# Graph layers on one NeuronCore: which engine makes the one-hot rows of the last part of the first segment sum

## The chip, the cores and the metric

The kernel runs on one core of a Trainium2 chip, as one launch. The metric is the device time in microseconds (us), the median over several runs; the same kernel is run with a profile once as well. TensorE is named PE in the rows (PEld is its loading of weights), VectorE is DVE, ScalarE is ACT, GpSimd is POOL, and SyncE, which issues most DMAs, is SP.

## What is computed

Two graph layers over 3125 nodes of 128 features and 53125 edges that are sorted by their target node `dst`. The change touches only a sum in the first layer:

```python
def _L0_gnn_ref(x, edge_index, W, b):
    row, col = (edge_index[0], edge_index[1])      # src, dst
    agg = jax.ops.segment_sum(x[col], row, num_segments=n)
    deg = jax.ops.segment_sum(jnp.ones((row.shape[0],)), row, num_segments=n)
    agg = agg / (deg[:, None] + 1e-06)
    h = jnp.concatenate([x, agg], axis=1)
    return jax.nn.relu(h @ W + b)
```

For each node, the features x[dst] of all edges that leave it are summed. Then x plus this result is normalized over its features, an attention layer over the same edges follows (scores, a softmax for each target node, a weighted sum), and a second normalization. The edge features are summed by `dst` on the way, for the attention layer's loops.

## The kernel before

`layer0` makes the sum in two passes that overlap. The edges lie in tiles of 125; a block is four tiles (U = 4), and there are 114 blocks (NB). The steps j of one unrolled loop are the same on all engines, and each engine goes through its own instructions in the order in which they stand, so that the order is written out by hand.

*First pass, steps 0 to 113.* ScalarE makes one-hot rows of `dst` (`make_onehot`), TensorE turns them and multiplies them with the node table, which spreads x[dst] to the edges (line 854), ScalarE copies them into `row`, and GpSimd scatters them to `sorted_rows` in HBM, sorted by the tile of 128 nodes in which `src` lies (line 400). Beside that, TensorE sums the edge features in bank `ps_a` and VectorE adds the bank to `attr_sum` (line 635).

*Second pass, the gathers.* The scatter is cut into five parts (NP). As soon as the rows of a part are in HBM, they are loaded back in blocks of four pairs, 27 blocks a part (G2), 135 in all, numbered q = 0 to 134. For a block:

- SP loads the rows into `row_in` (ring of 8 buffers, line 353), up to seven blocks ahead of the sums.
- Four one-hot tiles `onehot_s` (ring of 3 buffers) say which row belongs to which node. VectorE makes each by one instruction (`make_onehot_s`, line 652): column number plus the bucket's offset, compared with the row's `src`.
- TensorE (`sum_src`) clears the block's bank (`clear_window`, line 131) and then does eight matmul instructions for the four tiles (line 823).
- VectorE adds the bank to `src_sum` (`add_src`, line 641).

The code places the addition of block q - 1 on VectorE behind its one-hot rows of block q. Where a block writes is given by tables of numbers that an engine reads into registers (`numbers`, line 89, TENSOR_LOAD in the rows): TensorE reads twelve numbers of `pair_window` and twelve of `pair_offset` ahead of each block whose number divides by three; VectorE reads offsets (`pair_offset`) ahead of its one-hots, and nine numbers of `pair_base` ahead of the addition of blocks 0, 9, 18, ..., 108, 117, 126, behind the one-hots of the block that follows.

*The last part, blocks 108 to 134,* can only begin when all scatters have landed, at step 116, when the first pass has nothing left: one block per step up to step 142. This is the stretch that the change touches. Here the sums go to two banks by turns (`sum_bank`): `ps_g` for even blocks, `ps_a` for odd ones, so that TensorE may sum a block while VectorE adds the one before. And here the two engines take turns with the one-hot rows: `by_scalar` gives ScalarE blocks 109, 111, ..., 133 (FIRST_ODD = 109), VectorE keeps 108, 110, ..., 134. [...] VectorE reads its four offsets afresh for each of its blocks here, and twelve for three blocks in the parts before. After the last addition comes a barrier and the stage `nodes`.

Of the kernel before, what the change touches and what calls it, by code (L numbers as in the profile page):

```python
# [32 lines left out]
P = 128  # L33
BANK = 512
U = 4
B = 6
B2 = 8
# [132 lines left out]
def layer0(nc, g, m, a):  # L170
# [16 lines left out]
    windows = [slice(CR * p, CR * (p + 1) if p < NP - 1 else K) for p in range(NP)]  # L187
    ROWS = NP * T2 * P
    SKIP = 2.0 ** 17
    FIRST_ODD = (NP - 1) * G2 + 1  # L190

    def gathers(s):
        return [q for q, at in enumerate(when) if at == s]
# [1 line left out]
    with ExitStack() as ctx:  # L195
        def sb(name, shape, dt=F32):
            return ctx.enter_context(nc.sbuf_tensor(name, shape, dt))

        def sem(name):
            return ctx.enter_context(nc.semaphore(name))  # L200

        def psum(name, shape):
# [37 lines left out]
        tile_row = sb("tile_row", [1, K2])  # L240
        tile_low = sb("tile_low", [1, G2])
        place_i = sb("place_i", [TE, 3, K - CR * (NP - 1)], I32)
        shift_s = sb("shift_s", [P, U])
        apart_s = sb("apart_s", [P, U, P])
        place = sb("place", [TE, CR])
        place_t = sb("place_t", [CR, 2, TE])

# [24 lines left out]
        src_in, picks_ready, nodes_found, ends_of_slot, dst_ready = (  # L272
            sem("src_in"), sem("picks_ready"), sem("nodes_found"), sem("ends_of_slot"), sem("dst_ready"))
        numbers_ready = sem("numbers_ready")
        shift_ready, apart_s_ready = sem("shift_s_ready"), sem("apart_s_ready")
        more_ready, first_found, first_copied, ends_found, ends_copied = (
            sem("more_ready"), sem("first_found"), sem("first_copied"), sem("ends_found"), sem("ends_copied"))
        in_bucket_ready, total_found, total_copied, counts_found, start_ready, base_ready = (
# [11 lines left out]
            sem("apart_0_ready"), sem("onehot_ready"), sem("turned"), sem("turned_copied"), sem("spread_done"),  # L290
            sem("row_copied"), sem("meta_ready"))
        attr_summed, attr_added = sem("attr_summed"), sem("attr_added")
        onehot_s_ready, onehot_s_odd, src_summed, src_added = (
            sem("onehot_s_odd"), sem("onehot_s_ready"), sem("src_summed"), sem("src_added"))
        block = ctx.enter_context(nc.Block())
        step = Steps(dve_sem)
        MAIN = (NT - 1) * P
# [6 lines left out]
        def scattered(engine, blocks):  # L304

            for b in range(B):
                n = len(range(b, blocks, B))
                if n:
                    engine.wait_ge(row_out[b], 16 * U * n)

        def by_scalar(q):

            return q >= FIRST_ODD and (q - FIRST_ODD) % 2 == 0

        def sum_bank(q):

# [92 lines left out]
        def _(act):  # L409
# [29 lines left out]
                    turned_copied, 1)  # L439

            act.wait_ge(preset, COUNTED)
            act.activation(shift_s[:, 0:1], m.row_no[:], ACT.Abs).then_inc(shift_ready, 1)
            act.wait_ge(buckets_turned, 1)
            act.copy(bucket_t[:], ps_p[0:TE, 0:CC * CR]).then_inc(buckets_copied, 1)
            copy_totals(0)
# [3 lines left out]
            make_onehot(1)  # L449
            copy_turned(0)  # L450
            act.wait_ge(preset, PRESET)
            def make_onehot_s(q):
                act.wait_ge(row_back[q % B2], 16 * (q // B2 + 1))
                if q >= FIRST_ODD + 2:
                    act.wait_ge(apart_s_ready, U * ((q - FIRST_ODD) // 2))
                for u in range(U):
                    k = q * U + u
                    act.activation(shift_s[:, u:u + 1], row_in[q % B2][:, bass.ds(offsets[q][u], 1), P + 1], ACT.Identity,
                                   bias=m.bucket2[:, k:k + 1], scale=-1.0).then_inc(shift_ready, 1)
                act.wait_ge(shift_ready, 1 + U * ((q - FIRST_ODD) // 2 + 1))  # L460
                if q >= FIRST_ODD + 2:
                    act.wait_ge(onehot_s_odd, (q - FIRST_ODD) // 2)
                for u in range(U):
                    act.activation(apart_s[:, u, :], m.column[:], ACT.Abs, bias=shift_s[:, u:u + 1]).then_inc(
                        apart_s_ready, 1)
                act.wait_ge(apart_s_ready, U * ((q - FIRST_ODD) // 2 + 1))
                act.wait_ge(src_summed, q - RINGS + 1)
                act.activation(onehot_s[q % RINGS][:], apart_s[:], ACT.Relu, bias=1.0, scale=-1.0).then_inc(onehot_s_odd, 1)

            offsets = {}  # L470
            for j in steps:
                if j + 1 < NB:
                    copy_turned(j + 1)
                if j < NB:
                    act.wait_ge(spread_done, j + 1)
                    if j >= B:
                        act.wait_ge(row_out[j % B], 16 * U * (j // B))
                    act.copy(row[j % B][0:TE, :, 0:P], ps_x[0:TE, :].rearrange("p (u d) -> p u d", u=U)).then_inc(  # L478
                        row_copied, 1)
                if j + 2 < NB:  # L480
                    act.wait_ge(dst_ready, min(((j + 2) * U + U - 1) // CR, NP - 1) + 1)
                    make_onehot(j + 2)
                for q in gathers(j):
                    if by_scalar(q):
                        act.wait_ge(pairs_ready, NP)
                        offsets[q] = numbers(nc, act, m.offset2_i, q * U, U, U - 1)
                        make_onehot_s(q)
                if (p := phase_at.get((j, "totals"))) is not None:
                    copy_totals(p)
                if (p := phase_at.get((j, "window"))) is not None:  # L490
                    copy_places(p)
                if j == FIRST_AT + 1:
                    act.wait_ge(first_found, 1)
                    act.copy(m.first[0:TE, :], ps_p[0:TE, 0:K]).then_inc(first_copied, 1)
                for which in range(2):
                    if j == FIRST_AT + 2 + which:
                        act.wait_ge(ends_found, which + 1)
                        act.copy(m.end_rows[:, which, :], ps_p[0:4, 0:K]).then_inc(ends_copied, 1)

        @block.vector  # L500
        def _(dve):
# [156 lines left out]
            for j in steps:  # L658
# [7 lines left out]
                        bases = {j - 1 + k: v for k, v in enumerate(found)}  # L666
                    add_attr(j - 1, bases[j - 1])
                for q in gathers(j):
                    if not by_scalar(q):
                        if q % 3 == 0 or q >= FIRST_ODD:  # L670
                            n = 1 if q >= FIRST_ODD - 1 else 3
                            found = numbers(nc, dve, m.offset2_i, q * U, n * U, U - 1)
                            offsets = {q + k: found[k * U:(k + 1) * U] for k in range(n)}
                        make_onehot_s(q)
                    if q:
                        if (q - 1) % 9 == 0:
                            found = numbers(nc, dve, m.base2_i, q - 1, 9, g.NT - 1)
                            bases2 = {q - 1 + k: v for k, v in enumerate(found)}
                        add_src(q - 1, bases2[q - 1])
# [29 lines left out]
        def _(pe):  # L709
# [102 lines left out]
            def sum_src(q, places, tiles):  # L812
                bank = sum_bank(q)
                pe.wait_ge(src_added, q + 1 if q <= (NP - 1) * G2 else q)
                if bank is ps_a:
                    pe.wait_ge(attr_added, NB + 1)
                clear_window(pe, m, bank, P + 1)
                if by_scalar(q):
                    pe.wait_ge(onehot_s_odd, (q - FIRST_ODD) // 2 + 1)
                else:  # L820
                    pe.wait_ge(onehot_s_ready, U * (q + 1 - max(q - FIRST_ODD + 1, 0) // 2))
                for u in range(U):
                    mm = pe.matmul(bank[:, bass.ds(places[u], 1), 0:P + 1], onehot_s[q % RINGS][:, u, :],  # L823
                                   row_in[q % B2][:, bass.ds(tiles[u], 1), 0:P + 1], start=False, stop=(u == U - 1),
                                   skip_group_check=True)
                mm.then_inc(src_summed, 1)
# [873 lines left out]
```

## Time and profile before

| What | us |
|---|---|
| median of 3 runs | 1605.3 |
| lowest and highest of the 3 | 1601.24 and 1611.48 |
| the profiled execution's own time | 1606.48 |
| its span, first to last instruction | 1604.5 |

The profile is of one execution. Times in its rows are microseconds from the start of the span, if ns is not said. A row of the timeline is a run of equal instructions on one engine: start, length, engine, line, operation, what it writes and reads, how many (x4), and in brackets how long the engine stood idle ahead of it and what ended this. The idle time behind an arrow is inferred from semaphores: "issue" is a wait for nothing that the profile shows. PEclk is the clock granted to TensorE as a share of 2.4 GHz.

### The profile page before, as it was taken

What the parts mean: (1) busy time and instruction counts of PE and PEld (TensorE: products, weight loads), DVE (VectorE), ACT (ScalarE), POOL (GpSimd) and SP (SyncE); (2) the same over time, 40 slices, a digit from 0 to 9 for tenths busy, and PEclk for the clock granted to TensorE, in tenths of its full rate; (3) what the DMA queues carried; (4) which work ended last, traced back from release to release, by engine and by line L of the source; (5) the groups of instructions that cost most, each with busy time, mean ns of one, the idle gap of its engine ahead of it and who ended that gap; (6) DMA issues with size and microseconds to landing.
All of it is one profiled execution on the core that took longest, in us unless ns stands there. A gap on an engine that the chain in (4) does not pass through costs nothing. (4 is left out here: it accounts for less than half of the span.)

```text
span 1604.5 us, 33129 instructions
## 1 busy us (share of the span) xinstructions
PE 1193.2 (74%) x8732; PEld 1067.5 (67%) x8741; DVE 1043.0 (65%) x2389; ACT 815.2 (51%) x2163; POOL 951.3 (59%) x950
## 2 busy tenths in 40 slices
PE   4666677788788777777799678888878888888650
PEld 2555666677677766666676567777877787777640
DVE  6321123565556565555665469888988888888858
ACT  1354445545545445554734566666666566666411
POOL 3366566666666657676000477777777777777501
PEclk9897779999989999999999789999999999999865
DMA  2222224535544445454400343333333333333101
GB/s 67 76 89 82 76 71 146 153 118 151 151 126 148 129 132 156 148 155 127 130 1 26 87 124 102 97 98 100 102 98 97 98 100 99 93 103 90 27 1 40
DMA packets 177436, 160.94 MB, mean 100 GB/s; under 512 B 23337, under 2 KB 145023, under 8 KB 177261
## 3 DMA queue, kind: packets, MB, share of 16 engines
q1 hardware_dynamic: 148076, 100.82, 21.7%
q0 software_dynamic: 29184, 58.01, 12.1%
q8 instruction: 82, 1.34, 0.3%
q14 instruction: 94, 0.76, 0.2%
HBM read 127.10 MB, written 34.39 MB: 101 GB/s over the span
## 5 line engine op out<-in xcount | busy, mean ns | idle before, releaser
L1194 POOL DMA_INDIRECT xl<-xl_rows,src_idx x456 | 465.4, 1021 | 282.6 <-POOLq L937 144.0
L400 POOL DMA_INDIRECT sorted_rows<-row,place_idx x456 | 457.7, 1004 | 285.3 <-issue 234.6
L635 DVE TENSOR_TENSOR attr_sum<-attr_sum,ps_a 128x516 f32 x114 | 78.7, 690 | 224.2 <-PE ps_a L847 221.1
L1470 PE MATMUL ps_cs<-w_e,attr_t 128*125 128x128 f32 x912 | 190.3, 293 | 2.7 <-DVE work_c L1384 2.7
L1471 PE MATMUL ps_cs<-src_sum,onehot_ct 128*125 x912 | 189.0, 292 | 0.0
L809 PE MATMUL ps_t<-ident,onehot 125*128 125x125 f32 x456 | 81.5, 307 | 129.1 <-ACT onehot L432 108.3
L478 ACT COPY row<-ps_x 125x512 f32<-125x512 f32 x114 | 66.7, 585 | 204.9 <-PE ps_x L854 203.5
L641 DVE TENSOR_TENSOR src_sum<-src_sum,ps_g 128x516 f32 x122 | 84.0, 688 | 121.8 <-PE ps_g L823 121.8
L809 PEld LDWEIGHTS ps_t<-ident,onehot 125*128 125x128 f32 x456 | 54.9, 155 | 155.1 <-ACT onehot L432 131.6
L1470 PEld LDWEIGHTS ps_cs<-w_e,attr_t 128*125 128x125 f32 x912 | 151.7, 208 | 3.1 <-issue 2.6
L426 ACT ACTIVATE apart<-column,dst_lo 125x128 f32<-125x128 f32 x456 | 145.5, 392 | 10.6 <-DVEq L577 10.6
L1471 PEld LDWEIGHTS ps_cs<-src_sum,onehot_ct 128*125 128x125 f32 x912 | 150.5, 207 | 0.0
L652 DVE SCALAR_TENSOR_TENSOR onehot_s<-column,pair_bucket,row_in 128x128 f32<-128x128 f32 x488 | 138.6, 345 | 14.5 <-issue 12.6
L1208 ACT ACTIVATE apart<-column,dst_lo 125x128 f32<-125x128 f32 x456 | 145.4, 394 | 4.6 <-PEq L937 4.6
L438 ACT COPY onehot_t<-ps_t 128x500 f32<-128x500 f32 x114 | 65.6, 575 | 161.6 <-PE ps_t L809 161.6
L847 PE MATMUL ps_a<-attr,onehot 125*128 125x129 f32 x912 | 140.9, 304 | 0.0
L1219 ACT COPY attr_t<-ps_ce 128x500 f32<-128x500 f32 x114 | 65.5, 575 | 137.3 <-PE ps_ce L1436 137.3
L1497 PE MATMUL ps_m<-message,onehot_c 125*128 125x136 f32 x912 | 134.3, 293 | 0.0
L823 PE MATMUL ps_g<-row_in,onehot_s 128*128 x976 | 131.7, 278 | 3.0 <-DVE onehot_s L652 3.0
L847 PEld LDWEIGHTS ps_a<-attr,onehot 125*128 125x128 f32 x912 | 131.2, 220 | 2.9
L854 PE MATMUL ps_x<-x_nodes,onehot_t 128*125 x912 | 129.7, 289 | 0.0
L1497 PEld LDWEIGHTS ps_m<-message,onehot_c 125*128 125x128 f32 x912 | 121.4, 200 | 5.7 <-issue 0.2
(322 smaller groups left out, 2396.1 us busy)
## 6 DMA issues: line engine op xcount, KB each, us to landing
row_in<-sorted_rows SPq DMA_DIRECT2D x135, 264.0 KB, 3.2
attr<-in_ea SPq DMA_DIRECT2D x456, 62.5 KB
attr_c<-in_ea SPq DMA_DIRECT2D x456, 62.5 KB
sorted_rows<-row,place_idx POOLq DMA_INDIRECT x456
xl<-xl_rows,src_idx POOLq DMA_INDIRECT x456, 3.5
xl_rows<-x_nodes SPq DMA_DIRECT2D x5, 320.0 KB, 2.5
out<-x SPq DMA_DIRECT2D x4, 320.0 KB
sorted_rows<-x SPq DMA_DIRECT2D x5, 66.0 KB, 2.0
```

The lines of the kernel that those rows point to most:

```text
L400: pool.indirect_dma_start(out=m.sorted_rows.rearrange("p k w -> (p k) w"), out_offset=bass.IndirectOffsetOnAxis(ap=m.place_idx[:, k:k + 1] ...
L426: act.activation(apart[:, u, :], m.column[0:TE, :], ACT.Abs, bias=m.dst_lo[0:TE, j * U + u:j * U + u + 1], scale=-1.0).then_inc(apart_read ...
L652: dve.scalar_tensor_tensor(onehot_s[q % RINGS][:, u, :], m.column[:], m.bucket2[:, k:k + 1], src.broadcast_to([P, P]), ALU.add, ALU.is_equ ...
L809: mm = pe.transpose(ps_t[:, u * TE:(u + 1) * TE], onehot[j % RINGS][:, u, :], m.ident[0:TE, 0:TE])
L823: mm = pe.matmul(bank[:, bass.ds(places[u], 1), 0:P + 1], onehot_s[q % RINGS][:, u, :], row_in[q % B2][:, bass.ds(tiles[u], 1), 0:P + 1], ...
L847: mm = pe.matmul(ps_a[:, bass.ds(places_of[j][u], 1), 0:P + 1], onehot[j % RINGS][:, u, :], attr[j % B][:, u, :], start=False, stop=(u == ...
L854: mm = pe.matmul(ps_x[0:TE, u * P:(u + 1) * P], onehot_t[j % 2][:, u, :], m.x[:, bass.ds(nodes_of[j][u], 1), :], start=True, stop=True)
L1194: pool.indirect_dma_start(out=xl[off % RING][:, u, :], out_offset=None, in_=m.xl_rows, in_offset=bass.IndirectOffsetOnAxis(ap=m.src_idx[:, ...
L1208: act.activation(apart[:, u, :], m.column[0:TE, :], ACT.Abs, bias=m.dst_lo[0:TE, bass.ds(j * U + u, 1)], scale=-1.0).then_inc(apart_ready, 1)
L1470: pe.matmul(out, attr_t[off % 2][:, u, :], m.w_e[:], start=True, stop=False)
L1471: mm = pe.matmul(out, onehot_t[off % 2][:, u, :], m.src_sum[:, bass.ds(numbers_of["node", off][u], 1), 0:P], start=False, stop=True)
L1497: mm = pe.matmul(ps_m[:, bass.ds(numbers_of["window", w][u], 1), 0:W], onehot[w % RING][:, u, :], message[w % 2][:, u, :], start=False, st ...
```

## The change

In the last part VectorE makes the one-hot rows of all 27 blocks, by the code that it uses in the parts before; ScalarE's function, its two buffers and its semaphores are gone. TensorE waits for one count of one-hot tiles instead of two. VectorE reads twelve offsets ahead of each third block in this part too. The diff, without the declarations of semaphores:

```diff
-    FIRST_ODD = (NP - 1) * G2 + 1
...
-        shift_s = sb("shift_s", [P, U])
-        apart_s = sb("apart_s", [P, U, P])
+        early_s = sb("early_s", [P, U])
...
-        def by_scalar(q):
-
-            return q >= FIRST_ODD and (q - FIRST_ODD) % 2 == 0
...
-                for q in gathers(j):
-                    if by_scalar(q):
-                        act.wait_ge(pairs_ready, NP)
-                        offsets[q] = numbers(nc, act, m.offset2_i, q * U, U, U - 1)
-                        make_onehot_s(q)
...
                 for q in gathers(j):
-                    if not by_scalar(q):
-                        if q % 3 == 0 or q >= FIRST_ODD:
-                            n = 1 if q >= FIRST_ODD - 1 else 3
-                            found = numbers(nc, dve, m.offset2_i, q * U, n * U, U - 1)
-                            offsets = {q + k: found[k * U:(k + 1) * U] for k in range(n)}
-                        make_onehot_s(q)
+                    if q % 3 == 0:
+                        found = numbers(nc, dve, m.offset2_i, q * U, 3 * U, U - 1)
+                        offsets = {q + k: found[k * U:(k + 1) * U] for k in range(3)}
+                    make_onehot_s(q)
                     if q:
                         if (q - 1) % 9 == 0:
                             found = numbers(nc, dve, m.base2_i, q - 1, 9, g.NT - 1)
...
-                if by_scalar(q):
-                    pe.wait_ge(onehot_s_odd, (q - FIRST_ODD) // 2 + 1)
-                else:
-                    pe.wait_ge(onehot_s_ready, U * (q + 1 - max(q - FIRST_ODD + 1, 0) // 2))
+                pe.wait_ge(onehot_s_ready, U * (q + 1))
```

How the order on VectorE changes, at blocks 125 to 128. Before, from the last one-hot tile of block 126 (its rows are in `row_in6`) over the additions of 125 (`ps_a`) and 126 (`ps_g`) to the one-hots of 128 (`row_in0`); ISA rows are register instructions, which carry the waits:

```order
L652 SCALAR_TENSOR_TENSOR onehot_s0<-column,pair_bucket,row_in6 128x128
L641 ISA [waits src_added,src_summed]
L641 TENSOR_TENSOR src_sum<-src_sum,ps_a 128x516
L89 TENSOR_LOAD pair_base
L641 ISA [waits src_added,src_summed]
L641 TENSOR_TENSOR src_sum<-src_sum,ps_g 128x516
L89 TENSOR_LOAD pair_offset
L652 ISA [waits src_summed,row_back0]
L652 SCALAR_TENSOR_TENSOR onehot_s2<-column,pair_bucket,row_in0 128x128
```

Now, the same place (line 621 is the former 652, line 610 the former 641); four one-hot tiles of block 127 stand between:

```order
L610 ISA [waits src_added,src_summed]
L610 TENSOR_TENSOR src_sum<-src_sum,ps_a 128x516
L621 ISA [waits src_summed,row_back7]
L621 SCALAR_TENSOR_TENSOR onehot_s1<-column,pair_bucket,row_in7 128x128
...
L621 SCALAR_TENSOR_TENSOR onehot_s1<-column,pair_bucket,row_in7 128x128
L89 TENSOR_LOAD pair_base
L610 ISA [waits src_added,src_summed]
L610 TENSOR_TENSOR src_sum<-src_sum,ps_g 128x516
L621 ISA [waits src_summed,row_back0]
L621 SCALAR_TENSOR_TENSOR onehot_s2<-column,pair_bucket,row_in0 128x128
```

The one-hots of 127 now stand between the additions of 125 and 126, and the read of the base numbers stands behind them; the read of offsets ahead of 128 is gone, since 126 brought those of three blocks.

On ScalarE, the work for one of its blocks (109, whose rows are in `row_in5`), which stood behind the last copies of the first pass, before:

```order
L478 COPY row5<-ps_x 125x4x128 [waits row_out5,spread_done]
L89 TENSOR_LOAD pair_offset [waits pairs_ready]
L458 ISA [waits row_back5]
L458 ACTIVATE shift_s<-row_in5,pair_bucket 128x1
...
L464 ACTIVATE apart_s<-column,shift_s 128x128 [waits shift_s_ready]
L464 ACTIVATE apart_s<-column,shift_s 128x128 x3
L468 ACTIVATE onehot_s1<-apart_s 128x512 [waits src_summed,apart_s_ready]
```

None of these thirteen groups is left: behind that copy comes the barrier to the next stage. TensorE's instructions stand in the same order before and after.

## Rows read from the trace of the kernel before

**Rows 1.** The page, busy time of each engine over the span

```profile
PE 1193.2 (74%) x8732; PEld 1067.5 (67%) x8741; DVE 1043.0 (65%) x2389; ACT 815.2 (51%) x2163; POOL 951.3 (59%) x950
```

**Rows 2.** Busy time by stretch: PE, PEld, DVE, ACT, POOL, then PEclk, DMA share, GB/s

```profile
160.00:211.00 51.00, 35.26 (x183) 33.02 (x183) 8.10 (x17) 20.87 (x51) 28.52 (x29) 0.73 0.24 74
...
594.00:755.00 161.00, 119.65 (x1000) 109.43 (x998) 87.70 (x247) 81.16 (x191) 113.07 (x116) 1.00 0.46 140
...
774.62:778.03 3.41, 3.34 (x16) 3.17 (x17) 1.35 (x4) 1.51 (x6) 0.00 (x0) 0.50 0.26 79
756.60:806.95 50.35, 35.65 (x274) 31.18 (x273) 33.45 (x84) 34.75 (x117) 0.38 (x1) 0.97 0.48 136
```

**Rows 3.** Groups by line, 756.6 to 806.95 us: busy us, mean ns, idle before

```profile
L652 DVE SCALAR_TENSOR_TENSOR onehot_s<-column,pair_bucket,row_in 128x128 f32<-128x128 f32 x56 | 15.9, 346 | 0.9 <-DMA row_in<-sorted_rows 0.9
...
L641 DVE TENSOR_TENSOR src_sum<-src_sum,ps_g 128x516 f32 x15 | 10.4, 692 | 12.4 <-PE ps_g L823 12.4
L641 DVE TENSOR_TENSOR src_sum<-src_sum,ps_a 128x516 f32 x13 | 8.9, 686 | 4.5 <-PE ps_a L823 4.4
```

**Rows 4.** Timeline of one cycle, additions of blocks 120 to 123, then 126

```profile
782.04 0.69 DVE L641 TENSOR_TENSOR src_sum<-src_sum,ps_g 128x516 f32 x1 [0.87 <-PE ps_g L823]
...
782.65 1.14 DVE L652 SCALAR_TENSOR_TENSOR onehot_s<-column,pair_bucket,row_in 128x128 f32<-128x128 f32 x4
...
783.71 0.68 DVE L641 TENSOR_TENSOR src_sum<-src_sum,ps_a 128x516 f32 x1
...
783.96 1.16 PE L823 MATMUL ps_g<-row_in,onehot_s 128*128 x8 [0.74 <-DVE onehot_s L652]
...
785.27 0.69 DVE L641 TENSOR_TENSOR src_sum<-src_sum,ps_g 128x516 f32 x1 [0.88 <-PE ps_g L823]
...
786.36 0.38 PE L131 MATMUL ps_a<-zeros 128*128 128x258 bf16 x2 [1.24 <-DVE src_sum L641]
...
787.84 0.69 DVE L641 TENSOR_TENSOR src_sum<-src_sum,ps_a 128x516 f32 x1 [0.83 <-PE ps_a L823]
...
792.57 0.69 DVE L641 TENSOR_TENSOR src_sum<-src_sum,ps_g 128x516 f32 x1 [1.26 <-PE ps_g L823]
```

**Rows 5.** Timeline: additions of 108, 111, 114, 117, 129, 132, 134; ahead of 117, two more

```profile
759.85 0.69 DVE L641 TENSOR_TENSOR src_sum<-src_sum,ps_g 128x516 f32 x1 [1.50 <-PE ps_g L823]
...
765.65 0.69 DVE L641 TENSOR_TENSOR src_sum<-src_sum,ps_a 128x516 f32 x1 [0.81 <-PE ps_a L823]
...
770.30 0.69 DVE L641 TENSOR_TENSOR src_sum<-src_sum,ps_g 128x516 f32 x1 [1.19 <-PE ps_g L823]
...
774.14 1.14 DVE L652 SCALAR_TENSOR_TENSOR onehot_s<-column,pair_bucket,row_in 128x128 f32<-128x128 f32 x4
...
774.69 0.59 PE L131 MATMUL ps_a<-zeros 128*128 128x258 bf16 x2 [1.32 <-DVE src_sum L641]
...
777.16 0.69 DVE L641 TENSOR_TENSOR src_sum<-src_sum,ps_a 128x516 f32 x1 [1.88 <-PE ps_a L823]
...
798.38 0.69 DVE L641 TENSOR_TENSOR src_sum<-src_sum,ps_a 128x516 f32 x1 [0.84 <-PE ps_a L823]
...
803.03 0.69 DVE L641 TENSOR_TENSOR src_sum<-src_sum,ps_g 128x516 f32 x1 [1.19 <-PE ps_g L823]
...
806.26 0.69 DVE L641 TENSOR_TENSOR src_sum<-src_sum,ps_g 128x516 f32 x1 [0.88 <-PE ps_g L823]
```

**Rows 6.** Reads of tables, line 89, 755 to 807 us: ns minimum, median, maximum

```profile
L89 PEldq TENSOR_LOAD <-pair_window x9: 845/848/869, 756.4 to 799.8; - x9
...
L89 DVEq TENSOR_LOAD <-pair_base x3: 876/2073/2103, 757.3 to 790.2; - x3
```

**Rows 7.** The same line, 774 to 775 us, with its start

```profile
L89 DVEq TENSOR_LOAD <-pair_base x1: 2073/2073/2073, 774.6 to 774.6; - x1
```

**Rows 8.** The same line, 400 to 755 us, where VectorE reads twelve offsets

```profile
L89 DVEq TENSOR_LOAD <-pair_offset x26: 846/857/1059, 399.1 to 747.0; - x26
```

More of the change, by code:

```diff
@@ L274, in layer0 @@
         numbers_ready = sem("numbers_ready")
-        shift_ready, apart_s_ready = sem("shift_s_ready"), sem("apart_s_ready")
+        table_ready = sem("table_ready")
         more_ready, first_found, first_copied, ends_found, ends_copied = (
@@ L292, in layer0 @@
         attr_summed, attr_added = sem("attr_summed"), sem("attr_added")
-        onehot_s_ready, onehot_s_odd, src_summed, src_added = (
-            sem("onehot_s_odd"), sem("onehot_s_ready"), sem("src_summed"), sem("src_added"))
+        onehot_s_ready, src_summed, src_added = sem("onehot_s_ready"), sem("src_summed"), sem("src_added")
         block = ctx.enter_context(nc.Block())
@@ L441, in _ @@
             act.wait_ge(preset, COUNTED)
-            act.activation(shift_s[:, 0:1], m.row_no[:], ACT.Abs).then_inc(shift_ready, 1)
+            act.activation(early_s[:, 0:1], m.row_no[:], ACT.Abs).then_inc(table_ready, 1)
             act.wait_ge(buckets_turned, 1)
@@ L451, in _ @@
             act.wait_ge(preset, PRESET)
[L452 to L470, printed above, removed]
             for j in steps:
```

## The prediction

> **What bounds the kernel now.** I read the page first: over the whole span every engine is idle a fifth of the time or more, TensorE matmuls at 74%, VectorE at 65%, ScalarE at 51% [rows 1]. No share settles a change that touches one stretch, so I went to that stretch, the last part of the first layer. It runs from 756.6 us, when VectorE begins the one-hot rows of block 108, to 806.95 us, when the last addition ends. The windows view gives it 50.35 us: TensorE 35.65 busy, VectorE 33.45, ScalarE 34.75, POOL nothing but 0.38 [rows 2]. Nobody is full there; something alternates. The groups by line say what: VectorE stood 12.4 + 4.5 us ahead of its 28 additions, nearly all of it for TensorE's sums [rows 3]. POOL is idle and no addition waits for a DMA, so rows of memory do not set the pace.
>
> The timeline shows the pace. The additions of blocks 108 to 134 are one chain, each behind the sum of its block: block 108 at 759.85, block 134 at 806.26, so 26 steps in 46.41 us [rows 5]. TensorE reads its place and offset numbers for three blocks at once, ahead of each block whose number divides by three. So I cut the chain into cycles of three, from the addition of one such block to the next [rows 4, 5]:
>
> 108 to 111: 5.80; 111 to 114: 4.65; 114 to 117: 6.86; 117 to 120: 4.88; 120 to 123: 5.80; 123 to 126: 4.73; 126 to 129: 5.81; 129 to 132: 4.65; then 132 to 134: 3.23.
>
> Long and short ones alternate, and the pattern is who made the one-hot rows of the third block of the cycle (110, 113, 116, 119, ...). Where its number is even, VectorE did, and the cycle is long. Where it is odd, ScalarE did, and the cycle is short. Followed through the cycle 120 to 123 [rows 4], with 782.04 as zero: VectorE adds block 120 at 0; starts the one-hots of 122 at 0.61; they end at 1.75 (1.14 long); block 121 is added at 1.67; TensorE starts the matmuls of 122 at 1.92; it clears the bank for 123 only at 4.32, although 123's rows were there; block 123 is added at 5.80. The 2.40 us between 1.92 and 4.32 are the eight matmuls of 122 and two table reads, of which the first kind takes 0.848 us [rows 6]; the second comes right behind. With ScalarE making the third block's rows, they are ready while VectorE still adds, the matmuls begin sooner, and the table reads with them.
>
> **The change part by part.** *ScalarE's part goes.* Thirteen blocks (109, 111, ... 133) of four shifts, four distances and one Relu fall away, nearly all of the 34.75 us that ScalarE is busy there [rows 2]. Its next work is behind the end of the stage, so this gives nothing by itself: 0.
>
> *VectorE makes 13 more blocks*: 52 instructions of 346 ns [rows 3], 18.0 us if each stood alone, but four of them last 1.14 us in the timeline [rows 4], so 14.8 us. I place them in the cycle of 5.80 us. The one-hots of the fourth block (123 in the example; now VectorE's where ScalarE's before) go between the additions of 121 and 122: from 1.67 + 0.61 = 2.28 to 3.42. TensorE needs them behind 4.32, so 0.9 us are left. Those of 124 go between the additions of 122 (3.34 instead of 3.23) and 123: from 3.95 to 5.09, and the addition of 123 comes at 5.80. So 0.7 us are left. Both are covered by TensorE's wait. Were that cover gone, each block would cost VectorE 0.61 + 1.06 = 1.67 us, which is the pace of the second rival.
>
> *The third block is the part with a price.* Four cycles now have VectorE where ScalarE was. I take each at 5.80, as the three undisturbed long cycles have it (5.80, 5.80, 5.81): 111 to 114: +1.15; 117 to 120: +0.92; 123 to 126: +1.07; 129 to 132: +1.15. Together +4.29.
>
> *Numbers read by VectorE.* It now reads twelve offsets each third block instead of four each second one; twelve take 857 ns in the main stage [rows 8], and they stand ahead of the one-hots of 123, 126, ... In the cycle this can push 2.28 to 3.42 back to at most 3.13 to 4.27, still ahead of 4.32: 0, at worst some 0.1 a cycle. The nine base numbers are read three times, in 876, 2073 and 2103 ns [rows 6]. They stand behind the one-hots of 109, 118 and 127 and ahead of the additions of 108, 117 and 126. At 109 the short read hides. At 118 nothing moves: VectorE made 118 before too; the read began at 774.6 [rows 7], 0.5 us behind the start of its one-hots at 774.14, and ended at 776.7, and that cycle already has its 6.86 [rows 5]. At 127 it is new: before, no one-hots stood ahead of it. One-hots at 3.95, read from 4.4 to 6.5, addition some 0.2 later at 6.75 instead of 5.80: +0.95.
>
> *DMA and SP*: the loads of row_in wait for the same sums and go a little later with them; nothing waited for them behind the first blocks. 0. The loop ahead of block 108 issues the same instructions in the same order. 0.
>
> **Sum**: 4.29 + 0.95 = +5.2 us, so the additions end near 811.5. The profiled execution took 1606.48 us (span 1604.5), and would take 1611.7. That execution lies 1.2 us above the median of the three runs, so for the median I take 1605.3 + 5.2 = 1610.5.
>
> **Rivals.** *It costs nothing (1605.3).* VectorE was idle for 16.9 us in the stretch [rows 2] and the 14.8 us added fit. By busy shares alone this is the answer. The Trainium skill says it as a rule (Perfetto Trace Analysis, Optimizing Scalar/DVE Operations): handing work to ScalarE may pay where VectorE is saturated; at 66% it is not, so taking work back would be free. The rows speak against the rule here, since the idle time lies behind the third block's one-hots, not ahead of them; what speaks for it is that my cycle rests on a strict order that TensorE may loosen.
>
> *It becomes faster, at VectorE's pace (1602.3).* If the table reads were not what holds the long cycles, VectorE alone would set 1.67 us a block: 26 x 1.67 = 43.4 instead of 46.4, so -3.0. For it: before, blocks met at two engines whose hand-overs cost waits. Against it: the 2.40 us gap in a cycle in which VectorE had made all that TensorE needed [rows 4].
>
> *The clock falls, and it is clearly slower (1628.5).* Between 774.62 and 778.03 the granted clock was 0.50, the 1.2 GHz level [rows 2]. There, from the clearing of a bank at 774.69 to the addition at 777.16, a sum took 2.47 us [rows 5], against 1.48 at full clock (786.36 to 787.84) [rows 4]: +1.0. Two sums lie on the path of a cycle, so +2.0 a cycle; if all nine cycles ran so, +18, on top of 5.2: 1628.5. It decides beyond 1% from six of nine on. For it: TensorE's busy share falls from 35.65/50.35 = 0.71 to about 35.65/55.6 = 0.64, and between 160 and 211 us, at 35.26/51 = 0.69, the clock averaged 0.73. Against: in 594 to 755, at 119.65/161 = 0.74, it stayed at 1.00 [rows 2], and the longest stand of TensorE hardly grows. The skill's page TensorE: Matmul & The Clock Gate (HAM oscillation) has gaps between groups of matmuls take the clock to half; the one fall here came behind a gap of 1.32 us [rows 5], which goes with it, but other gaps of that kind in the stretch brought none. One or two such falls (3.4 us each; 3.4 of a cycle of 5.8 at +2.0 makes +1.2) are likely, and the run of before had one.
>
> That the change does not do what it says I rule out: the order of the changed program has four one-hot instructions of VectorE for every block of the part.
>
> **How the numbers follow.** A measurement of this kernel tells about 1% (16 us) from no change; single runs differ by 10 us here. Forecast (+2.5 to +9): 0.67. Nothing (-1 to +2.5): 0.17. VectorE's pace: 0.06. Clock: 0.10, of which 0.04 beyond 1%. Faster by over 1% would need 16 us out of a stretch of 50 whose TensorE work alone is 35: 0.01, for drift of the measurement. So faster 0.01, same 0.95, slower 0.04. The range goes from the fast rival, 1602, to the forecast with four cycles at the low clock and some spread, 1619.
>
> **What would show it.** Right: every cycle of three additions in the last part at 5.7 to 5.8 us, two of them (ending at 117 and 126) at 6.7 to 6.9, additions from 759.9 to about 811.5, and VectorE's idle time ahead of additions shrunk from 16.9 to about 7 us. Wrong: cycles near 5.0 (VectorE's pace), short cycles still alternating with long ones, a wait of TensorE for one-hots at every block (my 0.9 and 0.7 us of cover would be gone), or clock windows at 0.50 over most of the stretch.

## The result, and the profile after

Over 20 runs each, the changed kernel took a median of 1612.82 us (1605.53 to 1621.74) and the kernel before 1603.78 us (1596.62 to 1611.48): ratio 1.0051, 95% interval 1.0033 to 1.0069, so +8.2 us with 5.3 to 11.1 around it (the two medians lie 9.0 us apart). It is slower, by less than one per cent. A second comparison on another occasion (run e5 below) gave 1.0027 (1.0008 to 1.0045); the mean of the two, 1.0039, is +6.3 us.

The profiled execution hides this: its span is 1605.4 us against 1604.5. So the span must be cut at the stretch that the change touches. The page's busy times of the kernel after, over the span:

```profile
PE 1190.7 (74%) x8732; PEld 1062.5 (66%) x8741; DVE 1053.7 (66%) x2441; ACT 780.3 (49%) x2046; POOL 949.3 (59%) x950
```

VectorE has 52 instructions more. ScalarE has 117 fewer, which were four shifts, four distances |column - shift| and one Relu(1 - distance) for each of its 13 blocks, and 34.9 us less to do. The windows of the kernel after, for the last part and for three pieces of it (columns as in [rows 2]: PE, PEld, DVE, ACT, POOL, then PEclk):

```profile
759.35:816.73 57.38, 40.46 (x275) 33.92 (x273) 46.53 (x136) 0.00 (x0) 0.41 (x1) 0.91 0.42 120
767.04:770.45 3.41, 3.41 (x18) 3.28 (x17) 1.77 (x7) 0.00 (x0) 0.00 (x0) 0.51 0.28 81
790.93:794.34 3.41, 2.79 (x14) 2.62 (x15) 1.69 (x6) 0.00 (x0) 0.00 (x0) 0.51 0.30 87
804.58:807.99 3.41, 3.41 (x17) 3.23 (x18) 1.70 (x6) 0.00 (x0) 0.00 (x0) 0.51 0.00 0
```

The part took 57.38 us where it took 50.35 [rows 2]: +7.0. VectorE is busy 13.1 us more, and three windows lie at the 1.2 GHz level where there was one. What follows the part took 788.60 us instead of 797.55. It holds no changed instruction; a second execution of the changed kernel took 800.05 there and a second one of the kernel before 798.40, so these differences are from one execution to the next:

```profile
816.80:1605.40 788.60, 603.90 (x4511) 538.25 (x4520) 643.64 (x1324) 437.70 (x1232) 478.36 (x462) 0.90 0.29 80
```

```profile
818.55:1618.60 800.05, 611.74 (x4511) 545.31 (x4520) 644.49 (x1324) 438.02 (x1232) 479.54 (x462) 0.89 0.27 79
```

(The first is the kernel after, the second the same kernel in run e5.) Now the groups by line in the part, kernel after; they answer to [rows 3]:

```profile
L621 DVE SCALAR_TENSOR_TENSOR onehot_s<-column,pair_bucket,row_in 128x128 f32<-128x128 f32 x108 | 30.6, 345 | 2.5 <-issue 0.9 <-DMA row_in<-sorted_rows 0.9 <-PE ps_a L787 0.8
...
L610 DVE TENSOR_TENSOR src_sum<-src_sum,ps_g 128x516 f32 x15 | 10.3, 688 | 3.3 <-PE ps_g L787 3.2
L610 DVE TENSOR_TENSOR src_sum<-src_sum,ps_a 128x516 f32 x13 | 8.9, 687 | 5.9 <-PE ps_a L787 5.9
```

VectorE's idle time ahead of its additions fell from 16.9 to 9.2 us, less than the 14.7 us of one-hots that were put there (30.6 - 15.9): the rest is the longer stretch. One cycle of the kernel after, 117 to 120, in the timeline; it answers to [rows 4]:

```profile
781.20 0.69 DVE L610 TENSOR_TENSOR src_sum<-src_sum,ps_a 128x516 f32 x1 [0.81 <-PE ps_a L787]
...
782.85 0.69 DVE L610 TENSOR_TENSOR src_sum<-src_sum,ps_g 128x516 f32 x1
...
783.11 1.15 PE L787 MATMUL ps_a<-row_in,onehot_s 128*128 x8 [0.77 <-DVE onehot_s L621]
...
784.51 0.68 DVE L610 TENSOR_TENSOR src_sum<-src_sum,ps_a 128x516 f32 x1
785.11 1.13 DVE L621 SCALAR_TENSOR_TENSOR onehot_s<-column,pair_bucket,row_in 128x128 f32<-128x128 f32 x4
...
785.43 0.38 PE L131 MATMUL ps_g<-zeros 128*128 128x258 bf16 x2 [1.17 <-DVE src_sum L610]
...
787.24 0.69 DVE L610 TENSOR_TENSOR src_sum<-src_sum,ps_g 128x516 f32 x1 [1.00 <-PE ps_g L787]
```

Before, this cycle had ScalarE's rows in its third block and took 4.88 us. Now TensorE waits 0.77 us for VectorE's rows of 119, starts their matmuls 1.91 us into the cycle (783.11 - 781.20), and clears the bank for 120 at 4.23. Block 120 is added 1.81 us later, where 1.48 is usual [rows 4]. The whole takes 6.04 us.

The cycles of three additions, by the starts of the additions in the timelines of four executions (us):

| | 108-111 | 111-114 | 114-117 | 117-120 | 120-123 | 123-126 | 126-129 | 129-132 | 132-134 | sum |
|---|---|---|---|---|---|---|---|---|---|---|
| before | 5.80 | 4.65 | 6.86* | 4.88 | 5.80 | 4.73 | 5.81 | 4.65 | 3.23 | 46.4 |
| before again (e9) | 5.83 | 4.77 | 6.79* | 4.99 | 5.80 | 4.79 | 5.86 | 4.64 | 3.23 | 46.7 |
| changed | 6.68* | 5.70 | 6.23 | 6.04 | 6.77* | 6.19 | 6.76* | 5.94 | 3.21 | 53.5 |
| changed again (e5) | 5.76 | 5.69 | 6.80* | 6.06 | 5.79 | 6.20 | 5.80 | 6.51* | 3.21 | 51.8 |

A star marks a cycle that holds more than half of a low window of the clock (3.41 us each); the cycle of 5.94 holds the last third of one. The alternation of long and short is gone: the four short cycles have become long, and the long ones of before are as they were where the clock is full, except that the one from 114 to 117, which met a low window in both profiles of before, took 6.23 without one.

### The profile page after: what moved, and what is told of

Same layout as the page of the kernel before. It is cut to its first block and busy times, and to the rows that moved or that the text cites. A ratio compares the mean times of both kernels' runs of the same rounds, so it can differ in the third digit from the quotient of the medians.

```text
span 1605.4 us, 33022 instructions
## 1 busy us (share of the span) xinstructions
PE 1190.7 (74%) x8732; PEld 1062.5 (66%) x8741; DVE 1053.7 (66%) x2441; ACT 780.3 (49%) x2046; POOL 949.3 (59%) x950
## 5 line engine op out<-in xcount | busy, mean ns | idle before, releaser
L1434 PE MATMUL ps_cs<-w_e,attr_t 128*125 128x128 f32 x912 | 185.1, 286 | 2.3 <-DVE work_c L1348 1.7
L1435 PE MATMUL ps_cs<-src_sum,onehot_ct 128*125 x912 | 184.4, 286 | 0.0
L621 DVE SCALAR_TENSOR_TENSOR onehot_s<-column,pair_bucket,row_in 128x128 f32<-128x128 f32 x540 | 153.3, 345 | 15.7 <-issue 13.1
L1434 PEld LDWEIGHTS ps_cs<-w_e,attr_t 128*125 128x125 f32 x912 | 146.3, 201 | 2.7 <-issue 2.7
L1435 PEld LDWEIGHTS ps_cs<-src_sum,onehot_ct 128*125 128x125 f32 x912 | 145.8, 201 | 0.0
```

The source lines that it names most:

```text
L621: dve.scalar_tensor_tensor(onehot_s[q % RINGS][:, u, :], m.column[:], m.bucket2[:, k:k + 1], src.broadcast_to([P, P]), ALU.add, ALU.is_equ ...
L1434: pe.matmul(out, attr_t[off % 2][:, u, :], m.w_e[:], start=True, stop=False)
L1435: mm = pe.matmul(out, onehot_t[off % 2][:, u, :], m.src_sum[:, bass.ds(numbers_of["node", off][u], 1), 0:P], start=False, stop=True)
```

## The experiments

All runs are compared with the kernel before on the same chip. e1 to e4, e5 to e8 and e9 to e11 are three occasions, each with its own runs of the kernel before; "part" is the time from the addition of block 108 to that of 134 in the run's one profile.

| Run | ratio | 95% interval | part, us |
|---|---|---|---|
| changed kernel, first comparison | 1.0051 | 1.0033 to 1.0069 | 53.5 |
| e5 changed again | 1.0027 | 1.0008 to 1.0045 | 51.8 |
| e1 third block by ScalarE | 0.9969 | 0.9950 to 0.9989 | 44.9 |
| e2 second block by ScalarE | 1.0043 | 1.0018 to 1.0068 | 50.6 |
| e3 four offsets on VectorE | 1.0052 | 1.0028 to 1.0076 | 52.2 |
| e4 four numbers on TensorE | 1.0006 | 0.9983 to 1.0028 | 47.7 |
| e6 filler | 1.0032 | 1.0015 to 1.0048 | 50.6 |
| e7 base numbers by twelve | 1.0020 | 0.9999 to 1.0041 | 51.3 |
| e8 third block and twelve | 0.9997 | 0.9977 to 1.0018 | 41.9 |
| e9 before again | 0.9982 | 0.9961 to 1.0003 | 46.7 |
| e10 as e8 | 0.9999 | 0.9973 to 1.0025 | 43.6 |
| e11 as e1 | 1.0004 | 0.9981 to 1.0026 | 43.5 |

### Which block ScalarE makes: e1 and e2

Both start from the kernel before. ScalarE makes nine blocks instead of thirteen, of the remainder 2 in e1 and 1 in e2:

```diff
-            return q >= FIRST_ODD and (q - FIRST_ODD) % 2 == 0
+            return q >= FIRST_ODD and q % 3 == 2      # e1; == 1 in e2
```

The counts in the waits follow from that. Expected of e1:

> ScalarE makes the one-hot rows of every third block of the last part (110, 113, ... 134; nine blocks), VectorE the other 18. My theory is the table reads: a cycle of three additions is long (5.8 us) when VectorE makes the third block's rows and short (4.65 to 4.75) when ScalarE does. It expects all cycles from the addition of 108 to that of 132 at 4.65 to 4.8, but for +1 us in the two in which VectorE reads its nine base numbers behind one-hots (those ending at 117 and 126), so from the addition of 108 to that of 134 about 43 us where before has 46.4 and the changed kernel 53.5, and a total 3 to 5 us under before. Rival, VectorE's load: it makes 18 blocks, between before's 14 and the changed kernel's 27, so the stretch should be 48 to 49 us and the total about 3 us over before.

Expected of e2:

> The same number of blocks on ScalarE as in the run beside it, but the second of each cycle (109, 112, ... 133), with VectorE at 18 blocks again. The table reads' theory expects every cycle at 5.8 us, with nothing for the base numbers (they are read where VectorE has just had no one-hots): 8 x 5.8 + 3.2 = 49.6 us from the addition of 108 to that of 134, and 3 us over before. The load rival expects the same time as the run with the third block on ScalarE.

The two differ in nothing but the place of ScalarE's nine blocks, and VectorE has 18 in both, more than before. The part took 44.9 us in e1 and 50.6 in e2, the ratios are 0.9969 and 1.0043, and their intervals do not touch. (The repeat of e1, run e11, gave 1.0004, up to 1.0026, which does touch e2's; so the proof lies in the part, not in the totals.) The load on VectorE is not the price; which block it makes is. Where the clock was full and the long read of base numbers did not stand behind one-hots, e1's cycles were 4.66, 4.76, 4.77 and 4.66, and e2's 5.80, 6.05, 5.85, 5.80, 5.67, 5.81 and 5.70. In e2 that read comes behind no one-hots of VectorE; in e1 it does, twice, and those two cycles took 6.15 and 5.87, so it hides some of e1's gain. The cycle 120 to 123 in e1:

```profile
786.41 0.69 DVE L646 TENSOR_TENSOR src_sum<-src_sum,ps_g 128x516 f32 x1 [0.35 <-PE ps_g L828]
...
787.44 1.06 PE L828 MATMUL ps_g<-row_in,onehot_s 128*128 x8
787.54 0.69 DVE L646 TENSOR_TENSOR src_sum<-src_sum,ps_a 128x516 f32 x1 [0.44 <-PE ps_a L828]
...
789.68 0.38 PE L131 MATMUL ps_a<-zeros 128*128 128x258 bf16 x2 [1.19 <-issue]
...
791.17 0.69 DVE L646 TENSOR_TENSOR src_sum<-src_sum,ps_a 128x516 f32 x1 [0.23 <-PE ps_a L828]
```

Here TensorE's matmuls of block 122 start 1.03 us into the cycle, without a wait for one-hots (1.92 in [rows 4], where VectorE made them), the clearing for 123 comes at 3.27 instead of 4.32, the end at 4.76 instead of 5.80. All that was won is in front of TensorE's two table reads. My expectation of 43 us was missed by 1.9: the first two cycles took 6.30 and 5.30 beside a low window; the repeat e11 had 43.5.

### The reads of numbers: e3 and e4

e3 is the changed kernel with VectorE's reads cut to four, e4 the changed kernel with TensorE's reads cut to four, each in the last part alone:

```diff
-                    if q % 3 == 0:
-                        found = numbers(nc, dve, m.offset2_i, q * U, 3 * U, U - 1)
+                    if q % 3 == 0 or q >= (NP - 1) * G2:
+                        n = 1 if q >= (NP - 1) * G2 else 3
+                        found = numbers(nc, dve, m.offset2_i, q * U, n * U, U - 1)
```

e4 has the same two lines at `window2_i` and `offset2_i` on TensorE. Expected of e3:

> The changed kernel, but VectorE reads four offsets ahead of each block of the last part instead of twelve ahead of each third. The table reads' theory, in which this read on VectorE is hidden, expects the changed kernel's time within 1 us: from the addition of 108 to that of 134 51 to 54 us, total 6 to 9 us over before. Rival, VectorE's long read is what made the change dearer than my sum: then the cycles that do not meet a low clock go from 5.7 to 6.2 down to 5.7 at most, and 2 to 3 us come back.

Expected of e4:

> The changed kernel, but TensorE reads four places and four offsets ahead of each block of the last part instead of twelve and twelve ahead of each third. The table reads' theory expects these reads (about 0.35 us each) to lie in TensorE's wait for one-hots, so that VectorE's pace is left: 1.67 to 1.8 us a block, 26 x 1.7 = 44 us plus 2 us for the base numbers, 46 us from the addition of 108 to that of 134 where the changed kernel has 53.5, and the total at before's or some us under it. The load rival (VectorE makes 27 blocks and that is the price) expects no change from the changed kernel: 53 us and 8 us over before.

e3 took 52.2 us in the part with a ratio of 1.0052, e4 47.7 and 1.0006. TensorE's long reads are what the changed kernel waits for; VectorE's read of twelve offsets is hidden, as the sum had it. That shows in the cycles of e3 at full clock in which no base numbers are read: 5.78, 5.69, 5.80 and 5.80, as in the changed kernel (129 to 132, at 6.04, is open). The two cycles with such a read behind one-hots took 6.57 in e3, not 6.2. With four offsets read ahead of each block, the read of base numbers begins later, 4.2 us into the cycle (799.3 - 795.05) instead of 3.9; it ended at 801.4, and the addition of 126 came at 801.62. So the total of e3 does not give the price of the long offset reads by themselves; its cycles do. In e4 VectorE still makes all 27 blocks, and yet the part is 4.1 us shorter than in e5. The table reads of e4, 755 to 815 us, against those of [rows 6]:

```profile
L89 PEldq TENSOR_LOAD <-pair_offset x28: 329/331/844, 754.9 to 810.9; - x28
L89 PEldq TENSOR_LOAD <-pair_window x27: 331/334/345, 760.9 to 810.5; - x27
```

Three times two reads of 0.33 us are 2.0 us a cycle where two of 0.85 were 1.7. More reading, in smaller pieces, costs less, since each piece now lies in TensorE's wait for one-hots. The pace is then VectorE's:

```profile
784.09 0.69 DVE L610 TENSOR_TENSOR src_sum<-src_sum,ps_g 128x516 f32 x1
784.34 1.16 PE L787 MATMUL ps_a<-row_in,onehot_s 128*128 x8 [0.76 <-DVE onehot_s L621]
...
785.74 0.68 DVE L610 TENSOR_TENSOR src_sum<-src_sum,ps_a 128x516 f32 x1
...
787.65 0.69 DVE L610 TENSOR_TENSOR src_sum<-src_sum,ps_g 128x516 f32 x1 [0.18 <-issue]
...
789.31 0.68 DVE L610 TENSOR_TENSOR src_sum<-src_sum,ps_a 128x516 f32 x1
```

That is 1.65 from 118 to 119, 1.91 to 120 and 1.66 to 121; my 46 us took no account of the 0.25 to 0.4 us that VectorE's own twelve-number read costs each third block once nothing hides it.

### The clock: e5 and e6

e5 is the changed kernel unaltered. Expected:

> The changed kernel itself once more, as the base of the three runs beside it and for a second profile: 5 to 11 us over before. The theory that part of this is TensorE's clock expects two or three windows at the 1.2 GHz level in the last part again, each making the cycle that it meets about 1 us longer than 5.7; the rival, that the low windows of the first profile were chance, expects one or none, and a stretch of 50 to 51 us from the addition of 108 to that of 134.

The part took 51.8 us and met two low windows, the first in the cycle 114 to 117 (6.80), the second in 129 to 132 (6.51):

```profile
781.90:785.31 3.41, 3.41 (x17) 3.26 (x16) 1.65 (x6) 0.00 (x0) 0.00 (x0) 0.51 0.27 79
812.62:816.03 3.41, 3.41 (x18) 3.28 (x17) 2.27 (x9) 0.00 (x0) 0.00 (x0) 0.51 0.00 0
```

That is as the theory of the clock had it, two or three; but their number and place differ from one execution to the next (three and two here; one in the first profile of the kernel before, and in its second one and the end of another, just behind the addition of 108). What one costs is seen well. In the first profile the cycle 120 to 123 has a low window, and from the clearing of the bank to the addition it took 2.46 us instead of 1.48 in the same cycle of e5 (794.57 to 796.05):

```profile
791.55 0.59 PE L131 MATMUL ps_a<-zeros 128*128 128x258 bf16 x2 [1.24 <-DVE src_sum L610]
791.93 1.93 PE L787 MATMUL ps_a<-row_in,onehot_s 128*128 x8
...
794.01 0.69 DVE L610 TENSOR_TENSOR src_sum<-src_sum,ps_a 128x516 f32 x1 [1.72 <-PE ps_a L787]
```

The whole cycle took 5.79 in e5 and 6.77 here: +1.0 for this window. e6 adds matmuls of zeros into an unused bank:

```diff
                     sum_src(q, places2[q], tiles2[q])
+                    if q > (NP - 1) * G2 and q % 3 == 2 and q + 1 < len(when):
+                        for _ in range(4):
+                            pe.matmul(ps_t[:], m.zeros[:, 0:P], m.zeros[:], start=True, stop=True)
```

> The changed kernel, with four matmuls of zeros (512 columns, some 0.2 us each) into the unused bank ps_t behind the sum of each third block, where TensorE's array stands idle for 1.2 to 1.3 us while its table reads run. The sums are the same. If the clock's falls in the last part come from TensorE's thinner work there, the filler takes them away: no window at the 1.2 GHz level between the additions of 108 and 134, the stretch 50 to 51.5 us instead of 53.5, and 2 to 3 us come back. Rival, the falls have nothing to do with it (or the filler costs what it gives): as many low windows as in the changed kernel, and the same time or 1 us more.

No window fell between the additions of 108 and 134, but for 0.8 us behind that of 108, and the part took 50.6 us. The total (1.0032) cannot be told from the changed kernel's 1.0027 and 1.0051. One profile with none stands against three without the filler that had three, two and, in e7, two windows; but e3, without it too, had only one. That shows too little: that the filler holds the clock is likely by it and not shown.

### The base numbers: e7, and both gains together: e8

```diff
-                        if (q - 1) % 9 == 0:
-                            found = numbers(nc, dve, m.base2_i, q - 1, 9, g.NT - 1)
+                        n = 9 if q <= (NP - 1) * G2 else 12
+                        if (q - 1) % n == 0:
+                            n = min(n, len(when) - q + 1)
+                            found = numbers(nc, dve, m.base2_i, q - 1, n, g.NT - 1)
```

Expected of e7 (the changed kernel with this edit):

> The changed kernel, but in the last part VectorE reads its base numbers twelve at a time from numbers 108, 120 and 132 on, instead of nine at a time from 108, 117 and 126 on. 
Expected of e8 (e1 with this edit):

> Both together on the kernel before: ScalarE makes the third block of each cycle, VectorE the other two, and the base numbers are read by twelve as in the run beside it. Table reads' theory: all cycles 4.65 to 4.8 us where the clock is full, 8 x 4.7 + 2.4 = 40 to 42 us from the addition of 108 to that of 134 (44.9 with ScalarE's third blocks alone), total 4 to 7 us under before. Load rival: no better than the kernel before.

The reads of base numbers in the part, of the changed kernel and then of e8:

```profile
L89 DVEq TENSOR_LOAD <-pair_base x3: 858/2077/2080, 761.2 to 797.9; - x3
```

```profile
L89 DVEq TENSOR_LOAD <-pair_base x3: 753/845/862, 763.9 to 803.7; - x3
```

Twelve numbers from a place that divides by four take 0.85 us, nine from another place 2.08. Nor does the count alone set it: the last read of e7 and e8, of three numbers from 132, took 0.76 and 0.75. The expectation held for the cycle ending at 117, which came to 5.83 (6.23 in the changed kernel and 6.18 in e6, both at full clock there). The one ending at 126 took 6.33, but it met a low window, which the cycle in the other kernels did not. In e7:

```profile
803.55:806.96 3.41, 3.41 (x18) 3.28 (x18) 2.12 (x7) 0.00 (x0) 0.00 (x0) 0.50 0.34 85
```

```profile
802.22 0.68 DVE L610 TENSOR_TENSOR src_sum<-src_sum,ps_a 128x516 f32 x1
...
803.11 0.38 PE L131 MATMUL ps_g<-zeros 128*128 128x258 bf16 x2 [1.13 <-DVE src_sum L610]
...
803.33 1.76 PE L789 MATMUL ps_g<-row_in,onehot_s 128*128 x8
...
805.24 0.69 DVE L610 TENSOR_TENSOR src_sum<-src_sum,ps_g 128x516 f32 x1 [1.29 <-PE ps_g L789]
```

From the clearing to the addition it took 2.13 us. At the 1.48 of full clock the addition would come at 804.59 and the cycle take about 5.7 (an estimate), 0.5 less than the 6.20 with the long read. So the read does cost the changed kernel about 0.5 us there (its rows stand below, where the prediction is answered), and twelve-number reads take it away. Left open are the 0.3 us over 5.7 that 117 to 120 shows in every kernel in which VectorE makes all blocks with twelve-number reads (6.04, 6.06, 6.01, 6.06); in all four, 1.81 us instead of 1.48 pass between the clearing for 120 and its addition. Open too is the 6.05 of e2.

e8's part took 41.9 us as foreseen, the shortest of all, with cycles of 4.73 to 4.90 behind the first. Its total, 0.9997, was not as foreseen (4 to 7 us less). So e8, e1 and the kernel before were run once more:

> The kernel before itself, as a zero of the comparison and for a second profile of it: ratio 1.000 within 0.002, cycles of three alternating between 5.8 and 4.65 to 4.8 again, and 45 to 46.5 us from the addition of 108 to that of 134, one low-clock window more or less. The rival to my reading of cycles would be that the alternation was of one execution: then other cycles are long here.

> The same kernel as third_and_twelve, since its last part was 4.5 us shorter in the profile while its total showed nothing (ratio 0.9997, 0.9977 to 1.0018). If that was the spread of the measurement, the ratio is 0.996 to 0.998 this time and the last part 42 us again. Rival, the gain is given back outside the last part: ratio 1.000 again, and a later start of the part or a longer rest than in the second profile of before.

> The same kernel as third_by_scalar (ratio 0.9969 then, with a last part only 1.5 us shorter in a profile that met one low window and two long reads of base numbers). Spread of the measurement: ratio 0.997 to 0.9995, last part 43 to 45 us. Rival, long reads of base numbers do not count in the total and it is truly faster than with reads by twelve: 0.997 or lower again.

The alternation of before came again. For the totals, the kernel before against itself gave 0.9982 with an interval of plus and minus 0.0021: 3 us off zero with nothing changed. e10's part was 43.6 us (two of its first cycles beside a low window), its ratio 0.9999; e11's part 43.5, its ratio 1.0004. The parts of these four profiles are 1.5 to 4.8 us shorter than those of the kernel before, at each repetition, and the totals (mean of e1 and e11 0.9987, of e8 and e10 0.9998) show nothing firm. I found no place where e8 gives it back: what lies behind the part took 796.7 and 800.3 us, beside 797.6 and 798.4 in the two profiles of before, and the addition of 108 came at 765.5 and 761.1, beside 759.9 and 765.5. Whether e8 beats the kernel before by the 3 to 4 us of its part stays open; that it beats the changed kernel follows from two comparisons of each (1.0051 and 1.0027 against 0.9997 and 0.9999), though on their common occasion alone the intervals of e5 and e8 overlap.

## Why the prediction was right

**Direction and size.** Forecast +5.2 us; measured +8.2 (5.3 to 11.1), and +4.3 (1.3 to 7.2) on the second occasion. By the profiles, the part grew by 7.1 us in one and, taking the means of two each, by 6.1. The measured median, 1612.8, lies in the range of 1602 to 1619. The mechanism held; its sum came out near partly because terms that were too large and too small made up for each other, as told below.

**The third block has the price.** Of the four cycles taken at 5.80, 111 to 114 came to 5.70 and 5.69, and the start of the third block's matmuls to 1.91 us (1.92 was assumed). 117 to 120 was 0.25 longer, as said above, and 129 to 132, which met a low window in both profiles of the changed kernel, took 5.79 at full clock in e6. e1 against e2 shows it, and e4 shows that the table reads behind it are the other half.

**The cover of the added one-hots.** 0.9 and 0.7 us of cover were claimed for the other blocks that VectorE now makes. It held: the cycles that were long before did not grow (120 to 123: 5.80 before, 5.79 in e5), TensorE's waits for one-hots in the cycle shown come at the third block alone, and e1 puts 18 blocks on VectorE at no cost.

**The read of twelve offsets, at 0.** Right in the changed kernel, where TensorE's reads cover it (the cycles of e3 without base numbers).

**The base numbers, +0.95 in the cycle 123 to 126.** The mechanism was right and the size about twice too large: the cycle measured 6.19 and 6.20, not 6.75. I let the read begin 0.5 us behind the start of the one-hots, as it did once before, so from 4.4 to 6.5 in the cycle. In the changed kernel VectorE's register work runs ahead of its arithmetic, and the read began 0.3 us before the one-hots in front of it:

```profile
L89 DVEq TENSOR_LOAD <-pair_base x1: 2077/2077/2077, 797.9 to 797.9; - x1
```

```profile
797.61 0.68 DVE L610 TENSOR_TENSOR src_sum<-src_sum,ps_a 128x516 f32 x1
798.21 0.38 PE L131 MATMUL ps_g<-zeros 128*128 128x258 bf16 x2 [1.13 <-issue]
798.21 1.13 DVE L621 SCALAR_TENSOR_TENSOR onehot_s<-column,pair_bucket,row_in 128x128 f32<-128x128 f32 x4
798.43 1.09 PE L787 MATMUL ps_g<-row_in,onehot_s 128*128 x8
...
800.20 0.69 DVE L610 TENSOR_TENSOR src_sum<-src_sum,ps_g 128x516 f32 x1 [0.86 <-PE ps_g L787]
```

It lasted from 797.9 to 800.0, 3.9 to 6.0 in the cycle, and the addition came 0.2 us behind its end. The matmuls had ended at 799.52; 1.48 behind the clearing, the addition would have come at 799.69. So the read costs 0.5 us, though the profile puts the wait down to TensorE, and e7 agrees.

**The cycle ending at 117, taken as unchanged at 6.86.** Misread. Those 6.86 held a low window (774.62 to 778.03 in [rows 2]), as did the 6.79 of e9, and the prediction let them stand as the cycle's length with its read. At full clock the changed kernel took 6.23 and e6 6.18. There too the read ran ahead, and the addition of 117, at 781.20, came 0.2 us behind its end:

```profile
L89 DVEq TENSOR_LOAD <-pair_base x1: 2080/2080/2080, 778.9 to 778.9; - x1
```

```profile
779.25 1.13 DVE L621 SCALAR_TENSOR_TENSOR onehot_s<-column,pair_bucket,row_in 128x128 f32<-128x128 f32 x4
```

So two of the signs named for being right did not come: the cycles ending at 117 and 126 at 6.7 to 6.9, and an idle time of about 7 us ahead of VectorE's additions (9.2). The four cycles that the sum made longer came near it by errors that offset each other: they sum to 4.96 over before in the first profile (1.05, 1.16, 1.46 and 1.29, of which the last holds a third of a low window), against 5.24.

**The clock.** The forecast's +1.2 a window was near (+1.0), and its "one or two such falls" stood in the range but not in the sum. The first profile had three and e5 two, where before had one: over all cycles but the four, the first profile lies 2.15 us above before, which is their net effect. The rival, a clock low over most of the part, did not come: PEclk is 0.91 there. TensorE was busy 40.46 of 57.38 us, a share of 0.71 as before and not 0.64, but its matmuls are longer in the low windows. What makes the clock fall in one cycle and not in the next is not shown: TensorE stands 1.1 to 1.3 us ahead of a clearing in every cycle shown here, and most of them met no window.

**The rivals of no cost and of VectorE's pace.** Both fell. That VectorE, not being full, could take the work back for nothing was an inference of the prediction, and it is what failed in the first. It fell by the result, and by e2, in which VectorE has no more blocks than in e1 and yet costs 5.7 us more in the part; the second by 5.7 us a cycle instead of 5.0. e4 is what the second rival would have looked like: it needs the table reads out of the way.

## What to carry to other kernels

Idle time of an engine is room only for work that ends before someone waits for it. Ask of each piece that is moved who needs it next, and what that engine does in order behind it: here a wait of 0.8 us for one-hots delayed a serial table read of 1.7 us, and one block in three was dear, the other two free. A serial read can be cut into pieces that each fit into a wait, even if the pieces sum to more. And where a total moves by half a per cent, cut the profile at the changed stretch, since other stretches differ by more from one execution to the next.

## What the runs showed that was not expected

A read of nine numbers into VectorE's registers took 2.08 us from places 117 and 126 of the table and 0.86 from 108, and twelve took 0.85 from 108 and 120. In the whole profile of before, the reads from 0, 36, 72 and 108 took 0.86 to 0.88 us and the other eleven 2.07 to 2.31. So at an equal count the first number's place decides: short where it divides by four. What follows the part, with the same instructions, took 788.6 to 800.1 us. The kernel before, compared with itself over 12 and 29 runs, came out at 0.9982 (0.9961 to 1.0003). So one such comparison can't tell 0.2% from nothing, and this change measured 0.3% and 0.5% in its two.
